# A decoder layer in one kernel: the wait for attention's last store moved, and two pieces of cross-attention's first work placed in attention's last group

### What is the reference?

```python
x = _layernorm(x + _L0_attn_ref(x, ...))              # 16 heads of 16, rmsnorm and rope on q and k
x = _layernorm(x + _L0_xattn_ref(x, ctx, ctx, ...))   # 64 context keys for each batch
x = _layernorm(x + _L0_ffn_ref(x, ...))               # 32 experts x 4 sets, chosen by group maximum

def _L0_xattn_ref(q, k, v, Wq, bq, Wk, bk, Wv, bv, Wo, bo):
    ...
    attn = jax.nn.softmax(jnp.einsum('bhqd,bhkd->bhqk', qh, kh) * scale, axis=-1)
    out = jnp.einsum('bhqk,bhkd->bhqd', attn, vh)
    out = out.transpose(0, 2, 1, 3).reshape(B, Nq, C)
    return out @ Wo.T + bo
```

### What was edited?

SyncE no longer waits for attention's stores at the end of attention's block. It waits for them in cross-attention, before it loads the rows of chunk 6 (and x of chunk 7). The rows of chunk 2 are loaded by SyncE in attention's last group, into a buffer (at[1]) that chunk 1's rows have left; cross-attention turns them from there, and requests the rows of chunk 3 at once, without waiting for a turn. The scores of tile 0 of chunk 0 are made by TensorE at the end of attention, in a PSUM bank that both phases share, behind the last group's products and ahead of the last output's transposes. So that the buffers outlive the block, most of attention's SBUF tensors become slices of one tensor `big`, which cross-attention uses as x_all and w1.

```diff
-        wqkv = sb("wqkv", [P, 2, 3 * C])
+        views = rows_views(big)
+        wqkv = big[:, 0:1536].rearrange("p (c n) -> p c n", c=2)
...
-        qst = sb("qst", [P, 2, H // 2, N], F16)
+        qst = big[:, 8192:16384].bitcast(F16).rearrange("p (b j t) -> p b j t", b=2, t=N)
...
-        at = [tiles(freed_w[:, 0:1024]), tiles(freed_q[:, 3072:4096])]
+        at = [tiles(freed_w[:, 0:1024]), views["at"]]
...
-        S = [psum(f"S{n}", [P, 2 * QW]) for n in range(3)]
+        S = [psum("S0", [P, 2 * QW]), psum("S1", [P, 2 * QW]), bank]
...
+            def load_third_rows():
+                sp.wait_ge(early_taken, EARLY_JOBS.index((EARLY_GROUP + 2, 10)) + 1)
+                for t in range(CHUNK):
+                    src = attn_scratch[GPB:2 * GPB, t].rearrange("g p c -> p g c")
+                    sp.dma_start(at[1][:, t, :].rearrange("p (g c) -> p g c", g=GPB), src).then_inc(third_rows, 16)
...
+                if i == GROUPS - 1:
+                    load_third_rows()
                 store_attn(2 * i)
                 if i + 1 < GROUPS:
                     load_shift(i + 1)
             store_attn(2 * GROUPS - 1)
-            for half in range(2):
-                sp.wait_ge(attn_written[half], 16 * GROUPS)
+            sp.wait_ge(third_rows, 16 * CHUNK)
             sp.wait_ge(second_rows, 16 * (CHUNK + 2))
...
+            pe.wait_ge(early_taken, len(EARLY_JOBS))
+            pe.wait_ge(keys_set, 2)
+            pe.wait_ge(exp_done, 2 * STEPS)
+            score_tile(pe, kept, S[2], 0, 0)
             pe.wait_ge(at_taken, 2 * GROUPS - 1)
-            pe.wait_ge(early_taken, len(EARLY_JOBS))
             turn_output(2 * GROUPS - 1)
...
+def score_tile(pe, kept, bank, c, t):
+    for g in range(2):
+        for r in range(2):
+            rows, col = slice(r * ROW_TILE, (r + 1) * ROW_TILE), r * 512 + g * TILE_HEADS * KC
+            mm = pe.matmul(bank[:, col:col + TILE_HEADS * KC], kept["qT"][rows, g, t * P:(t + 1) * P],
+                           kept["kbd"][rows, c // 2, g].rearrange("p h k -> p (h k)"), start=True, stop=True)
+    return mm
...
-            load_at(A0)
             load_x(A0)
             load_x(A0 + 1)
             for k in range(A0 + 1, CHUNKS):
-                sp.wait_ge(full["aT"], a_count(k - 1))
+                if k == CHUNKS - 2:
+                    for half in range(2):
+                        sp.wait_ge(attn_written[half], 16 * GROUPS)
+                if k > A0 + 1:
+                    sp.wait_ge(full["aT"], a_count(k - 1))
                 load_at(k)
...
             def turn_rows(k):
-                pe.wait_ge(at_loaded, a_count(k) * 16 * CHUNK)
-                turn(W[0], at).then_inc(full["aT"], 1)
+                wait(pe, at_loaded, (k - A0) * 16 * CHUNK)
+                turn(W[0], first_at if k == A0 else at).then_inc(full["aT"], 1)
...
-                if now:
+                if now and c > 0:
                     scores(c, 0)
...
             def maximum(c, t):
-                dve.wait_ge(full["S"], p_count(c, t))
+                wait(dve, full["S"], s_count(c, t))
```

More of the change, by code:

```diff
@@ L71, in newton_rsqrt_by_tiles, with attention_phases @@
         link(nc.vector.scalar_tensor_tensor(out=y, in0=t, scalar=1.5, in1=y, op0=ALU.add, op1=ALU.mult))
-def attention_phases(nc, io, qk_parts, attn_scratch, shift_scratch, b2p, ones, ident, early):
+def attention_phases(nc, io, qk_parts, attn_scratch, shift_scratch, b2p, ones, ident, early, big, attn_written, bank):
     with ExitStack() as ctx:
@@ L84, in sem @@
             return ctx.enter_context(nc.semaphore(name))
-        wqkv = sb("wqkv", [P, 2, 3 * C])
[L87 to L91, removed]
+        views = rows_views(big)
+        wqkv = big[:, 0:1536].rearrange("p (c n) -> p c n", c=2)
+        cos = big[:, 4608:4736].rearrange("p (t d) -> p t d", d=D)
+        sin = big[:, 4736:4864].rearrange("p (t d) -> p t d", d=D)
+        scales = big[:, 8160:8192].rearrange("p (a d) -> p a d", d=D)
+        rope_c = big[:, 4864:5120].rearrange("p (t a d) -> p t a d", a=2, d=D)
+        rope_s = big[:, 5120:5376].rearrange("p (t a d) -> p t a d", a=2, d=D)
         peak = sb("peak", [P, 2])
@@ L100, in attention_phases @@
         sq = early[:, 7168:8192].rearrange("p (u c) -> p u c", u=2)
-        ra = sb("ra", [P, 2, 2, 2 * C])
-        rb = sb("rb", [P, 2, 2 * C])
-        ms, rstd, nt, nh = (sb(n, [P, 2 * 2 * H]) for n in ("ms", "rstd", "nt", "nh"))
+        ra = big[:, 1536:3584].rearrange("p (n u c) -> p n u c", n=2, u=2)
+        rb = big[:, 3584:4608].rearrange("p (u c) -> p u c", u=2)
+        ms = sb("ms", [P, 2 * 2 * H])
+        rstd, nt, nh = (big[:, a:a + 2 * 2 * H] for a in (7968, 8032, 8096))
         one, magic = sb("one", [P, 2 * 2 * H], I32), sb("magic", [P, 2 * 2 * H], I32)
         minus_half, eps = sb("minus_half", [P, 2 * 2 * H]), sb("eps", [P, 2 * 2 * H])
-        parts = sb("parts", [P, SPLIT, 4, 2, P], F16)
-        qst = sb("qst", [P, 2, H // 2, N], F16)
+        parts = big[:, 5376:6400].bitcast(F16).rearrange("p (s c u t) -> p s c u t", s=SPLIT, c=4, u=2)
+        qst = big[:, 8192:16384].bitcast(F16).rearrange("p (b j t) -> p b j t", b=2, t=N)
         kst = sb("kst", [P, 2, H // 2, N], F16)
@@ L111, in attention_phases @@
         prob = sb("prob", [P, PROBS, HG, QW])
[L112 to L117, removed]
+        oT = big[:, 6400:7424].rearrange("p (n q) -> p n q", n=2)
+        rden = big[:, 7936:7968].rearrange("p (n w) -> p n w", n=2)
+        attn = views["attn"]
+        b2 = big[:, 1536:3584].rearrange("p (s c) -> p s c", c=C)
+        b2_less = big[:, 3584:4608].bitcast(BF16).rearrange("p (s c) -> p s c", c=C)
         b2_mask = sb("b2_mask", [P, 2])
@@ L121, in attention_phases @@
         kept = kept_views(early)
-        freed_w = wqkv[:].rearrange("p c n -> p (c n)")
+        freed_w, freed_q = big[:, 0:1536], big[:, 8192:12288]
         freed_k = kst[:, 0].rearrange("p j t -> p (j t)").bitcast(F32)
-        freed_q = qst[:, 0].rearrange("p j t -> p (j t)").bitcast(F32)
         def tiles(t):
             return t.rearrange("p (t c) -> p t c", t=CHUNK)
-        at = [tiles(freed_w[:, 0:1024]), tiles(freed_q[:, 3072:4096])]
+        at = [tiles(freed_w[:, 0:1024]), views["at"]]
         row_bv = freed_w[:, 1024:1280]
@@ L166, in attention_phases @@
         o_copied, at_ps, at_taken, rden_ready = sem("o_copied"), sem("at_ps"), sem("at_taken"), sem("rden_ready")
-        attn_written = [sem(f"attn_written{n}") for n in range(2)]
+        third_rows, keys_set = sem("third_rows"), sem("keys_set")
         row_scores, row_taken, rows_turned = sem("row_scores"), sem("row_taken"), sem("rows_turned")
@@ L805, in key_blocks @@
                                             kT[:, m, b, None, :].to_broadcast([P, TILE_HEADS, KC]),
-                                            head_mask[:, :, None].to_broadcast([P, TILE_HEADS, KC]), ALU.mult)
+                                            head_mask[:, :, None].to_broadcast([P, TILE_HEADS, KC]), ALU.mult) \
+                        .then_inc(keys_set, 1)
             def values_out(n, b):
@@ L981, with rows_views @@
 CHOSEN = 2
+def rows_views(big):
+    return {"attn": big[:, 7424:7936].rearrange("p (t h d) -> p t h d", t=KT, d=D),
+            "at": big[:, 11264:12288].rearrange("p (t c) -> p t c", t=CHUNK)}
+def score_tile(pe, kept, bank, c, t):
[5 more added lines that the diff above has]
+    return mm
 def route_views(early):
@@ L1007, in norm_factors, with cross_attention_phase @@
     return nc.vector.scalar_tensor_tensor(out=minus, in0=mean, scalar=-0.5, in1=rsqrt[0], op0=ALU.mult, op1=ALU.mult)
-def cross_attention_phase(nc, io, attn_scratch, x_all, w1, ident, router, early):
+def cross_attention_phase(nc, io, attn_scratch, attn_written, x_all, w1, first_at, ident, router, early, bank):
     with ExitStack() as ctx:
@@ L1045, in cross_attention_phase @@
         W = [psum(f"W{n}", [P, 2 * 512]) for n in range(2)]
-        SS = [psum(f"SS{n}", [P, 2 * 512]) for n in range(2)]
+        SS = [bank, psum("SS1", [P, 2 * 512])]
         at_loaded, w1_loaded = sem("at_loaded"), sem("w1_loaded")
@@ L1069, in p_count, with s_count @@
             return k * CHUNK + t + 1
+        def s_count(k, t):
+            return p_count(k, t) - 1
         PROB_BANK = (0, 1, 0, 1)
@@ L1147, in scores @@
                     pe.wait_ge(z_ready, p_count(c, t - 2))
[L1148 to L1154, removed]
+                score_tile(pe, kept, SS[t % 2], c, t).then_inc(full["S"], 1)
             def turn_probs(k, t):
@@ L1304, in query_out @@
                 act.wait_ge(full["q"], b_count(k))
-                act.wait_ge(full["S"], p_count(k - 1, CHUNK - 1))
+                act.wait_ge(full["S"], s_count(k - 1, CHUNK - 1))
                 for half in range(2):
@@ L1430, in choose @@
                 if k == 0:
-                    dve.wait_ge(full["S"], p_count(LAST, CHUNK - 1))
+                    dve.wait_ge(full["S"], s_count(LAST, CHUNK - 1))
```

(19 more changed lines are left out.)

### Where does the old version spend its time?

One profiled execution on the slowest core, in us unless ns is written; L12 is line 12 of the kernel. 1 busy time (PEld: TensorE's weight loads), 2 busy tenths in 40 slices (PEclk: granted clock), 3 DMA queues, 4 the chain that ended last, 5 costly groups with the idle time before them and its releaser, 6 DMA issues. The chain is left out here.

```text
span 973.8 us, 19366 instructions
## 1 busy us (share of the span) xinstructions
PE 854.2 (88%) x7708; PEld 402.3 (41%) x7708; DVE 533.7 (55%) x1119; ACT 744.0 (76%) x1120; POOL 242.8 (25%) x168
## 2 busy tenths in 40 slices
PE   5769999999999999998999997999999856558993
PEld 2422323322232233232333334666666534357772
DVE  7964435434443444341233235888888876436674
ACT  2349899989899898999999992887888755435466
POOL 4423202220221022029200003555554300001012
PEclk9789999999999999999999997999999989969996
DMA  3235323212220221143600004111500040000004
GB/s 127 81 103 162 81 58 88 66 32 57 77 56 25 74 77 40 38 121 97 181 7 7 12 11 114 44 44 44 183 20 2 1 173 2 3 3 3 3 2 173
DMA packets 92311, 60.70 MB, mean 62 GB/s; under 512 B 41008, under 2 KB 87984, under 8 KB 91824
## 3 DMA queue, kind: packets, MB, share of 16 engines
q1 hardware_dynamic: 92208, 59.28, 20.6%
HBM read 42.48 MB, written 16.78 MB: 61 GB/s over the span
## 5 line engine op out<-in xcount | busy, mean ns | idle before, releaser
L604 ACT ACTIVATE prob<-S 128x1024 f32<-128x1024 f32 x512 | 480.3, 1027 | 47.5 <-PE S L397 47.5
L411 PE MATMUL O<-prob,vall 128*32 128x512 f32 x2048 | 247.7, 602 | 0.0
L397 PE MATMUL S<-qst,kst 64*128 64x512 f16 x1024 | 167.7, 384 | 15.8 <-ACT prob L604 10.3
L397 PEld LDWEIGHTS S<-qst,kst 64*128 64x128 f16 x1024 | 35.2, 94 | 189.9 <-ACT prob L604 170.3
L411 PEld LDWEIGHTS O<-prob,vall 128*32 128x32 f32 x2048 | 53.7, 109 | 117.0 <-issue 111.0
L924 POOL TENSOR_TENSOR early<-early 128x1024 f32<-128x1024 f32 x11 | 21.9, 1989 | 272.5 <-DVE early L717 272.5
L1498 POOL TENSOR_TENSOR pn<-pr,rden 128x1024 f32<-128x1024 f32 x32 | 60.8, 1903 | 38.5 <-DVE rden L1388 38.5
L330 PE MATMUL X<-wqkv,early 128*128 128x256 f32 (+1 forms) x176 | 65.5, 505 | 2.5 <-DVE parts L686 2.5
L1491 POOL TENSOR_TENSOR x_all<-early 128x1024 f32<-128x1024 f32 x8 | 18.9, 2365 | 161.3 <-POOLq L76 117.6
L717 DVE COPY early<-X 128x512 f32<-128x512 f32 x22 | 15.2, 692 | 77.9 <-PE X L330 77.8
L731 DVE COPY oT<-O 128x512 f32<-128x512 f32 x32 | 22.0, 689 | 54.5 <-PE O L411 54.5
(11 more groups left out here) (210 smaller groups left out, 1358.7 us busy)
## 6 DMA issues: line engine op xcount, KB each, us to landing
qk_parts<-parts SPq DMA_DIRECT2D x64, 128.0 KB, 2.0
kst<-qk_parts SPq DMA_DIRECT2D x128, 64.0 KB, 2.3
qst<-qk_parts SPq DMA_DIRECT2D x128, 64.0 KB, 2.4
attn_scratch<-attn SPq DMA_DIRECT2D x32, 128.0 KB, 2.0
w<-in_W SPq DMA_DIRECT2D x1, 4096.0 KB, 14.8
w<-in_W2T SPq DMA_DIRECT2D x1, 4096.0 KB, 12.9
out<-x_all SPq DMA_DIRECT2D x8, 512.0 KB, 2.7
at<-attn_scratch SPq DMA_DIRECT2D x24, 128.0 KB, 2.9
```

The lines of the kernel that those rows point to most:

```text
L397: mm = pe.matmul(S[tile % 3][:, parity * QW:(parity + 1) * QW], kst[rows, b % 2, pair, kt * P:(kt + 1) * P], qst[rows, b % 2, pair, qh * Q ...
L411: mm = pe.matmul(O[h * VW:(h + 1) * VW, :], vall[:, (b * KT + kt) % VSLOTS, g * HG + h, :], prob[:, n % PROBS, h, :], start=(kt == 0), sto ...
L604: nc.scalar.activation(prob[:, n % PROBS, 2 * j:2 * j + 2, :].rearrange("p h q -> p (h q)"), S[tile % 3][:], ACT.Exp, scale=1.0 / (D ** 0. ...
```

### How long did it take before?

| what | value |
|---|---|
| time, median of 3 runs | 971.23 us (969.1 to 974.14) |
| the profiled execution: time, span | 975.69 us, 973.8 us |
| busy: PE, ACT, DVE, POOL | 854.2 (88%), 744.0 (76%), 533.7 (55%), 242.8 us (25%) |
| last exponential of attention ends | 584.49 us of the span |
| first instructions of cross-attention start | 591.0 us |
| store attn_scratch<-attn, 128 KB | 2.0 us from issue to landing, median of 32 |
| load at<-attn_scratch, 128 KB | 2.9 us from issue to landing, median of 24 |

### What was expected?

Bound by a serial hand-over, not throughput: the third maximum 6.2 us earlier (7.1 at full clock, two in five), including 1.7 from the block's start, against 0.2 for the early tile; likely sum 6.4, forecast 964.8 us, range 961.6 to 968.3.

### What happened to the run time?

Change in run time: -0.45%.

Over 20 runs each, the kernel after took 967.81 us in the median (964.52 to 971.01) and the kernel before 974.14 us (968.71 to 980.05). The ratio is 0.9955 with a 95% interval of 0.9939 to 0.9972: of 974 us that is 4.4 us, between 2.7 and 5.9. The two medians alone lie further apart, 6.3 us, just outside that interval; this text goes by the ratio, and the difference of 1.9 us between the two measures is left open. The profiled execution of after took 966.93 us, with a span of 965.1 us.

The account below looks back on a forecast made before the run.

Parts of the forecast that it names:

- the block starts 1.7 us earlier: At the change from attention to cross-attention: with the last store's wait moved, the block starts at about 589.3, 1.7 us sooner.
- the third maximum comes 6.2 us earlier: In cross-attention's chunk 0: VectorE's third maximum starts near 595.3 instead of 601.48, with TensorE at half clock.
- The less likely case: At cross-attention's start: TensorE's shorter idle leaves the clock at 2.4 GHz, VectorE becomes the limit, 7.1 us gained; two in five.
- the early tile delays attention's end: At attention's end: scoring tile 0 ahead of the last output's transposes costs about 0.2 us, mostly hidden by VectorE's copy.
- the start of this third maximum sets the phase: In cross-attention: VectorE, ScalarE and GpSimd hand chunk 0 on with short waits, so the third maximum's 6.2 us gain carries on.
- the likely sum of 6.4 us: Whole kernel: the likely total gain from the earlier third maximum, with the early tile's cost and the clock chance considered.
- the strongest way to a slower kernel: In attention: moved buffers or four last-group loads cost 0.1 us per exponentials' group (16), some microseconds more in chunk 0: 973 us.

### Where the prediction held, and the step that failed

The main cause of the measured gain is that cross-attention's first tiles reach VectorE sooner: its third maximum came 5.73 us behind attention's end instead of 12.90. The largest part of that is that TensorE no longer waits for chunk 2's rows. Before, it stood 2.62 us for that load, and VectorE 3.44 us for the third tile behind it. With the early load alone taken back from the kernel after, chunk 2's first maximum came 3.4 us later in the trace, and the ratio to before was 0.9990 (0.9964 to 1.0017) instead of 0.9955 (0.9939 to 0.9972): 3.4 of the 4.4 us, with intervals that overlap. The parts do not add up, so a share depends on what stands beside it. Against a kernel with only the moved buffers, chunk 2's first maximum came 1.6 us earlier with the early load alone, 2.5 us with the moved wait alone, 4.9 us with both, and 5.3 us with the early load and the early tile but without the moved wait. In times, the moved wait alone measured 0.9981 and the early load alone 0.9987 (both intervals reach 1), the two together 0.9965, and the early load with the early tile 0.9952.

Point by point:

- Said: the block starts 1.7 us earlier once the last store's landing is no longer waited for. Measured 1.54 us: 0.92 us behind attention's last division instead of 2.46. Right. The landing of a 128 KB store through SyncE's queue took 2.0 us in the median of 32 in the kernel before. For transfers issued through GpSimd, the Trainium skill, "DMA: Bandwidth & Descriptors", section "Anatomy of one DMA — SWDGE (gpsimd) path", gives a fixed cost of about 2.0 us for setup and completion, plus the bytes at 436 GB/s; by that a store of this size would take about 2.3 us, an estimate. The 2.0 us measured here, on another queue, are a little less.
- Said: the third maximum comes 6.2 us earlier at half clock or 7.1 us with the clock kept at 2.4 GHz, the latter at two in five. Measured 7.17 us, with the granted clock at 1.00 in the block's first 6 us instead of 0.50. The less likely case came, and its size was right. (Two tiles of 2.44 us from 589.3 end at 594.2 and not at 594.3; that changes nothing.)
- Said: the early tile delays attention's end by about 0.2 us. Measured 0.12 us.
- The step that failed is "the start of this third maximum sets the phase", by which the likely sum of 6.4 us was carried unchanged to the end of the kernel. The gain was kept to chunk 1's first maximum (7.04 us) and not beyond: the query of chunk 1 fell into a half-clock stretch and took 5.32 us instead of 3.70, and at chunk 2 5.94 us were left. The prediction looked at the clock only at the block's start; it did not allow for a stretch of 1.2 GHz at a later wait of TensorE. That stretch is not simply the first one moved: with the early load alone, half clock stood at the block's start and again at the query (5.40 us). In eight traces of kernels with this stage, chunk 1's first maximum to chunk 2's took 22.89 to 22.92 us in the six whose query ran in 3.70 us, and 24.02 us in the two where it took 5.32 and 5.40.
- The wait, which the prediction put at 1.7 us of the sum, added almost nothing on top of the other two parts: with it alone put back the kernel measured 0.9952 (0.9926 to 0.9978), after 0.9955, and at chunk 2 it stood at 46.30 us behind attention's end against 46.21. Its block started 1.6 us later, but its half-clock stretch lay on the second tile, where TensorE had slack, and its query ran in 3.70 us. Without the early tile beside it the wait was worth more: 2.5 us at chunk 2 alone, and 3.3 on top of the early load.
- The rest of the shortfall is outside the hand-over, and its cause stays open. The likely sum put a cost of the moved buffers, and any change in attention ahead of the hand-over and in the phases behind it, at nothing. At chunk 2 the trace of after had gained 5.94 us, by the ratio the kernel gained 4.4 (2.7 to 5.9). The kernel with nothing but the moved buffers measured 1.0015 (0.9986 to 1.0045), 1.5 us slower, where its trace had gained 0.5 at chunk 2; in all seven kernels with moved buffers the gain by the ratio is 0.9 to 2.0 us smaller than the gain at chunk 2 (by the medians in six of them, not in after). TensorE's wait ahead of group 12, the first of attention's last batch, was 1.49 us in the one trace of before and 1.61 to 2.46 us in these seven. In five of them a half-clock stretch followed in group 12; in the profile after the clock was at 0.61 and 0.71 there, and the group took 33.05 us instead of 30.49, but with the buffers alone it took 30.41. This suggests a cost of the buffers of 1 to 2 us and does not show it; whether their places lengthen that load, or chance did, no run tells.
- Said, as the strongest way to a slower kernel: the moved buffers cost 0.1 us in each of the exponentials' 16 groups, or the loads inside the last group slow it. Not seen in that form: the last group took 31.72 us from its first exponential's start to its last one's end in both traces (552.76 to 584.49, and 555.29 to 587.02). Ten groups of attention, the second to the eleventh, took 33.07 us each in before and 33.06 in after.
- The median of after, 967.81 us, lies in the stated 961.6 to 968.3, and that is partly luck: before itself was at 974.14 over 20 runs and not at the 971.23 of its first three, from which the forecast was counted. By the two medians the gain is 6.3 us, close to the forecast sum; by the ratio, which is used throughout, it is 4.4 us, and its interval (2.7 to 5.9) leaves 6.4 out. That is 0.45% faster, where over 0.5% had been given 0.72.

The Trainium skill, "TensorE: Matmul & The Clock Gate", section "What's actually happening", says that the array is throttled by default, that recent activity releases it, and that how many matmuls run slow varies from run to run of one kernel. The traces agree with the two levels: four matmuls of the logits took 3.63 us in before and 1.94 in after, and the turn of chunk 2's rows 1.97 and 1.09 us; the query's 5.32 us against 3.70 lie between, as only a part of it ran slow. With one trace of each kernel, no run here shows how the slow matmuls vary within one kernel.

### What carries over to other kernels?

At a change of phase, find for each engine what ends its first idle time, and take the chain as a whole: the store's wait and the load's wait stood one behind the other, and taking both away gained 4.9 us at chunk 2 where each alone gained 2.5 and 1.6. Then see which parts can stand in for each other: here the moved wait brought 0.1 us once the rows and the first tile were early. A load that opens a phase can be issued in the phase before where a buffer is free by then: this one cost the last group nothing (31.72 us in both traces). Where idle time leaves TensorE at half clock, follow the gain to the next steady stage of the pipeline before you add it to the sum. Measure a rearrangement of buffers on its own, since it may have a price. And do not read the effect of a change of some microseconds from the difference of two spans: here the spans differed by 8.7 us, the hand-over by 5.9, the time by 4.4.

### What did the runs show of the hardware?

The same idle time ahead of the same matmuls ended both ways: the query of chunk 1 followed 2.66 us of waiting in the kernel after and took 5.32 us, and 2.66 us of waiting with the early tile put back and took 3.70. From chunk 7's last maximum to the last phase's first matmul, the eight traces took between 110.15 and 115.94 us with the same instructions; the granted clock was 0.86 in the shortest and 0.82 in the longest, and TensorE was busy 68.1 and 74.2 us. And the change of block itself, from the end of attention's last VectorE instruction to the first instruction of the next block, took 0.86 to 0.92 us in the four kernels that do not wait for the stores there, and 2.46 to 2.55 us in the four that do.
